# Gram triangles of 2048 batches: whole sets flipped ahead of their products, DVE empties every fourth bank of flips, the last turn inside PE's loop

## The chip, the cores and the metric

The kernel runs on one core of a Trainium2 chip. The metric is the device time of one execution in microseconds. PE is TensorE, DVE VectorE, ACT ScalarE, POOL GpSimd, SP SyncE, the engine that issues the DMA transfers here.

## The reference

```python
# x: r_dense_features, (2048, 64, 128) float32
_IU, _JU = np.triu_indices(64, k=1)
gram = jnp.einsum('bfd,bgd->bfg', x, x)
return gram[:, _IU, _JU]          # (2048, 2016) float32
```

For each batch the 64 rows of 128 numbers are multiplied with each other, and the part above the diagonal is stored, row by row. 67.11 MB are read and 16.52 MB written.

## The kernel before

**Tiling.** A set is 128 batches; there are 16 (SETS). A set has two halves (e = 0, 1), a half four quads (q), and one half of one quad, 16 batches, is a lot: 512 KB of x, so 8 lots a set. A load brings a lot as 8 tiles of 128 rows of x by 128. x_rows has room for 8 lots, so the load of a lot for the next set waits until PE has flipped the same lot of this one.

**Flips.** PE needs the 128 numbers of a row along the partitions, so it transposes each 128x128 tile through a matmul with the identity: a flip (line 177). Four flips fill one bank of PSUM; two banks are a lot, eight a half, 16 a set, 64 flips. flip_ps is a ring of four banks: bank n may be filled once bank n - 4 has been copied to x_flipped. ACT does all these copies (line 222): for the quads 0 and 1 of a half one bank at a time, 128x512, for the quads 2 and 3 both banks at once, 128x1024.

**Grams.** gram(s, e) multiplies a half: 64 batches, in 16 steps of four quads, each product on 32 columns of the array. Its wide part (line 187) has 128 products of 63 columns into wide_ps (two banks), its narrow part (line 194) 128 products of 31 columns into narrow_ps (one bank). DVE copies wide_ps (line 257, 128x1008) and ACT narrow_ps (line 231, 128x496) to columns[parity], one of two buffers by the set's parity. wide_ps and narrow_ps are single: a gram's wide part waits until the gram before it was copied.

**Order on PE.** The halves alternate: ahead of the loop flip(0, 0); a pass of the loop is flip(s, 1), gram(s, 0), flip(s + 1, 0), gram(s, 1), for s = 0 to 14; behind it, written out a second time, flip(15, 1), gram(15, 0), gram(15, 1). Each waits for semaphores that count copies.

**The triangle.** columns holds the products with the batches on the free dimension. DVE turns them with 32x32 transposes: corner (line 278, 128x992), then 15 pairs of narrow columns (line 269, two columns at once, 128x64) and a single one (line 282), then the 16 pairs of the squares (line 269 again). This is done one set late: body(s) of DVE is the copy of gram(s, 0), corner and rows of s - 1, the copy of gram(s, 1), squares of s - 1. After the last set corner, rows and squares of set 15 follow. POOL copies 31 pieces of the corner to triangles (line 122) after each corner; in the last set ACT takes 14 of them (line 245) and POOL 17.

**SP.** It waits, lot by lot, for the flips of a lot and issues the load of the next set's same lot (line 133). After the last lot of set s it waits for squares and POOL of set s - 2 and issues the store of that set (line 136, 1008 KB). Set 15 is stored in three parts.

**Program text.** ACT's and DVE's sets are bodies for two sets in a loop, with the first two and the last two sets written out (over_sets). POOL's and SP's are written out in full.

Of the kernel before, what the change touches and what calls it, by code (L numbers as in the profile page):

```python
# [5 lines left out]
def build_gram_triangle(nc, x, out):  # L6
# [4 lines left out]
    P = 128  # L11
# [32 lines left out]
    with ctx:  # L44
# [6 lines left out]
        def sem(name):  # L51
            return ctx.enter_context(nc.semaphore(name))
# [15 lines left out]
        flip_in_sbuf = sem("flip_in_sbuf")  # L68
        wide_in_psum = sem("wide_in_psum")
        narrow_in_psum = sem("narrow_in_psum")  # L70

# [22 lines left out]
        def last(s):  # L94
            return isinstance(s, int) and s == SETS - 1

        CORNERS = NARROW
        SQUARES = HALF // 2
# [66 lines left out]
        @block.tensor  # L165
        def _(pe):
            def flip(s, e):
                for q in range(QUADS):
                    pe.wait_ge(x_loaded[e * QUADS + q], (s + 1) * 16)
                    for i in range(BANKS):  # L170
                        n = (e * QUADS + q) * BANKS + i
                        if not (first(s) and n < RING):

                            pe.wait_ge(flip_in_sbuf, s * SET_BANKS + (n - RING + 1))
                        for j in range(i * PER_BANK, (i + 1) * PER_BANK):
                            at = (n % RING * PER_BANK + j % PER_BANK) * P
                            t = pe.transpose(flip_ps[:, at:at + P], x_rows[:, e * QUADS + q, j, :], ident[:, :])  # L177
                        t.then_inc(flip_in_psum, 1)

            def gram(s, e):  # L180
                at = x_flipped[:, e].rearrange("d q (b f) -> d q b f", f=F)
                pe.wait_ge(flip_in_sbuf, s * SET_BANKS + (e + 1) * HALF_BANKS)
                pe.wait_ge(wide_moved, s * HALVES + (e + 1))
                for p in range(LOT):
                    for q in range(QUADS):
                        rows = at[:, q, p, :]
                        m = pe.matmul(wide_ps[q * HALF:(q + 1) * HALF, p * F:p * F + WIDE],  # L187
                                      rows[:, HALF:], rows[:, :WIDE], start=True, stop=True)
                m.then_inc(wide_in_psum, 1)
                pe.wait_ge(narrow_moved, s * HALVES + (e + 1))  # L190
                for p in range(LOT):
                    for q in range(QUADS):
                        rows = at[:, q, p, :]
                        m = pe.matmul(narrow_ps[q * HALF:(q + 1) * HALF, p * HALF:p * HALF + NARROW],  # L194
                                      rows[:, :HALF], rows[:, :NARROW], start=True, stop=True)
                m.then_inc(narrow_in_psum, 1)


            pe.wait_ge(ident_ready, 1)
            flip(0, 0)  # L200
            with pe.Fori(0, SETS - 1) as s:
                flip(s, 1)
                gram(s, 0)
                flip(s + 1, 0)
                gram(s, 1)
            flip(SETS - 1, 1)
            gram(SETS - 1, 0)
            gram(SETS - 1, 1)

        @block.scalar  # L210
        def _(act):
            def flip_out(s, e):

                for q in range(QUADS):
                    for a, b in ((0, 1), (1, 2)) if q < 2 else ((0, 2),):
                        n = (e * QUADS + q) * BANKS + b
                        act.wait_ge(flip_in_psum, s * SET_BANKS + n)

                        flips = slice(a * PER_BANK, b * PER_BANK)
                        rows = x_flipped[:, e, q].rearrange("d (p j) -> d p j", j=FLIPS)  # L220
                        lot = flip_ps[:, :].rearrange("d (l j p) -> d l p j", j=FLIPS, p=P)[:, q % 2]
                        act.activation(rows[:, :, flips], lot[:, :, flips], ACT.Copy).then_inc(flip_in_sbuf, b - a)  # L222

            def narrow_out(s, parity, e):
                act.wait_ge(narrow_in_psum, s * HALVES + (e + 1))
# [14 lines left out]
            flip_out(0, 0)  # L240
# [6 lines left out]

        @block.vector
        def _(dve):
            def wide_out(s, parity, e):  # L250
                dve.wait_ge(wide_in_psum, s * HALVES + (e + 1))
# [3 lines left out]
                to = columns[parity][:, NARROW:, e * LOT:(e + 1) * LOT]  # L255
                products = wide_ps[:, :].rearrange("r (k c) -> r c k", c=F)[:, :WIDE, :]
                dve.tensor_copy(to, products).then_inc(wide_moved, 1)  # L257

            def place(c, of_wide):

# [10 lines left out]
            def corner_and_rows(s, parity):  # L271
                dve.wait_ge(wide_moved, (s + 1) * HALVES + 1)
                dve.wait_ge(narrow_moved, (s + 1) * HALVES + 1)
# [4 lines left out]
                dve.transpose(corner[parity][:, :, :], columns[parity][:, NARROW + HALF:, :]).then_inc(corner_turned, 1)  # L278
                for n in range(0, NARROW - 1, 2):
                    turn(parity, n, n + 1, place(n, False), place(n + 1, False))  # L280
                n = NARROW - 1
                dve.transpose(triangles[parity][:, place(n, False):place(n, False) + HALF], columns[parity][:, n, :])\  # L282
                    .then_inc(rows_turned, 1)

            def squares(s, parity):

                dve.wait_ge(rows_turned, s + 1)
                for c in range(0, HALF, 2):
                    turn(parity, NARROW + c, NARROW + c + 1, place(c, True), place(c + 1, True)).then_inc(squares_done, 1)
# [9 lines left out]
            dve.memset(triangles[0][:, :PAD], 0.0).then_inc(wide_moved, 1)  # L299
            dve.memset(triangles[1][:, :PAD], 0.0).then_inc(narrow_moved, 1)  # L300
            over_sets(dve, body)
            corner_and_rows(SETS - 1, 1)
            squares(SETS - 1, 1)


# [13 lines left out]
```

## Time and profile before

| what | before |
|---|---|
| time, median of 3 runs | 257.22 us (256.44 to 259.04) |
| time of the profiled execution | 256.88 us |
| its span, first to last instruction | 255.1 us |
| PE busy | 221.2 us, 87% |
| ACT busy | 150.2 us, 59% |
| DVE busy | 121.5 us, 48% |
| POOL busy | 67.4 us, 26% |
| DMA read and written | 67.11 MB and 16.52 MB, 328 GB/s over the span |
| mean granted clock of PE | 0.964 |

The profile is that of one execution. The span is what the traces show; the time of the execution is 1.8 us more. Busy time is a sum over the span and says nothing of whether an engine was waited for; the chain of waits does. "issue" as a releaser is idle time for which the profile shows nothing that the engine waited for. PE's weight loads are listed apart (PEld) and overlap the products. Products are pipelined, so that their listed times overlap; the distance between starts is their pace.

### The profile page before, as it was taken

The page shows a single profiled execution, that of the slowest core. Times are in us where ns is not written, and L with a number is a line of the kernel's source. Part 1 is how long each engine was busy: PE and PEld are TensorE (multiplying, and loading weights), DVE is VectorE, ACT ScalarE, POOL GpSimd, SP SyncE. Part 2 cuts the span into 40 slices and gives each one's busy share as a digit, 9 for nine tenths or more (in the row PEclk, how much of TensorE's full clock was granted, in tenths as well). Part 3 has the DMA queues.
Part 4 walks back from the last instruction along what each step waited for, and adds up shares of the span by engine and source line. Part 5 has one row for each costly group of instructions (what it writes and reads, how often), then busy time and mean ns, then how long its engine had stood idle before and what let it go on. Part 6 is the DMA issues. An engine that isn't in the chain of part 4 may idle for free.

```text
span 255.1 us, 20607 instructions
## 1 busy us (share of the span) xinstructions
PE 221.2 (87%) x9216; PEld 212.2 (83%) x9216; DVE 121.5 (48%) x562; ACT 150.2 (59%) x239; POOL 67.4 (26%) x488
## 2 busy tenths in 40 slices
PE   3957569999999999999999999999999999999410
PEld 3857569899998999999999999999999999998410
DVE  0010012636465656546363636565655546464584
ACT  3833326667776666666666677766666666666020
POOL 1000000606051422415060606051332406060611
PEclk9997959999999999999999999999999999999985
DMA  7997808889999999999999999999999999964034
GB/s 261 419 409 261 298 8 275 278 297 353 397 362 404 361 411 353 416 330 418 345 414 374 358 399 380 397 370 409 344 411 349 415 324 417 363 268 168 4 163 166
DMA packets 21041, 83.85 MB, mean 329 GB/s; under 512 B 2336, under 2 KB 2464, under 8 KB 21024
## 3 DMA queue, kind: packets, MB, share of 16 engines
q1 hardware_dynamic: 21024, 83.63, 86.8%
q8 instruction: 9, 0.15, 0.2%
q14 instruction: 8, 0.07, 0.1%
HBM read 67.11 MB, written 16.52 MB: 328 GB/s over the span
## 4 chain that ended last, share of the span: by engine, by line
PE 83%; issue 8%; DMA 4%; DVE 2%; SPq 1%; DVEq 0%
PE flip_ps L177 45%; PE wide_ps L187 24%; PE narrow_ps L194 14%; DMA x_rows<-x_dram 4%; DVE triangles L269 2%; SPq L133 1%; DVE corner L278 0%; DVEq L44 0%; DVE triangles L282 0%
## 5 line engine op out<-in xcount | busy, mean ns | idle before, releaser
L222 ACT ACTIVATE x_flipped<-flip_ps 128x512 f32<-128x512 f32 (+1 forms) x192 | 129.0, 743 | 18.7 <-PE flip_ps L177 18.4
L177 PE MATMUL flip_ps<-ident,x_rows 128*128 128x128 f32 x1024 | 123.8, 281 | 9.6 <-DMA x_rows<-x_dram 4.7
L177 PEld LDWEIGHTS flip_ps<-ident,x_rows 128*128 128x128 f32 x1024 | 115.9, 144 | 12.6 <-issue 10.9
L122 POOL COPY triangles<-corner 128x10 f32<-128x10 f32 (+30 forms) x482 | 66.7, 196 | 181.6 <-DVE corner L278 181.6
L257 DVE COPY columns<-wide_ps 128x1008 f32<-128x1008 f32 x32 | 38.6, 1207 | 128.4 <-PE wide_ps L187 128.4
L187 PE MATMUL wide_ps<-x_flipped 128*32 128x63 f32 x4096 | 63.4, 219 | 4.7 <-issue 4.7
L187 PEld LDWEIGHTS wide_ps<-x_flipped 128*32 128x32 f32 x4096 | 58.0, 110 | 10.2 <-issue 10.2
L269 DVE STREAM_TRANSPOSE triangles<-columns 128x64 f32<-128x64 f32 x496 | 65.7, 205 | 0.0
L231 ACT ACTIVATE columns<-narrow_ps 128x496 f32<-128x496 f32 x32 | 18.7, 584 | 78.3 <-PE narrow_ps L194 78.3
L194 PE MATMUL narrow_ps<-x_flipped 128*32 128x31 f32 x4096 | 43.2, 198 | 10.0 <-issue 10.0
L194 PEld LDWEIGHTS narrow_ps<-x_flipped 128*32 128x32 f32 x4096 | 40.8, 110 | 10.5 <-issue 10.5
L278 DVE STREAM_TRANSPOSE corner<-columns 128x992 f32<-128x992 f32 x16 | 19.2, 1202 | 0.9 <-issue 0.9
L282 DVE STREAM_TRANSPOSE triangles<-columns 128x32 f32<-128x32 f32 x16 | 2.7, 171 | 0.0
L245 ACT ACTIVATE triangles<-corner 128x31 f32<-128x31 f32 (+13 forms) x14 | 1.7, 209 | 1.3 <-DVE corner L278 1.3
L222 ACT ACT_TABLE_LOAD x1 | 1.3, 1283 | 0.7 <-PEq L313 0.7
L299 DVE MEMSET triangles<- 128x32 f32 x1 | 0.1, 85 | 0.8 <-PEq L313 0.8
L112 POOL TENSOR_SCALAR_AFFINE_SELECT ident<-ident 128x128 f32<-128x128 f32 x1 | 0.3, 292 | 0.2 <-POOL ident L110 0.2
L110 POOL MEMSET ident<- 128x128 f32 x1 | 0.2, 204 | 0.3 <-POOLq L313 0.3
L313 POOL MEMSET const-float32-0.0<- 128x1 f32 x1 | 0.1, 98 | 0.2 <-issue 0.2
L313 POOL MEMSET const-bfloat16-1.0<- 128x1 bf16 x1 | 0.1, 102 | 0.0
L313 POOL MEMSET const-uint8-127<- 128x1 uint8 x1 | 0.1, 102 | 0.0
L313 POOL MEMSET const-float32-1.0<- 128x1 f32 x1 | 0.1, 98 | 0.0
(1 smaller groups left out, 0.1 us busy)
## 6 DMA issues: line engine op xcount, KB each, us to landing
x_rows<-x_dram SPq DMA_DIRECT2D x128, 512.0 KB, 7.8
out_dram<-triangles SPq DMA_DIRECT2D x15, 1008.0 KB, 10.6
out_dram<-triangles SPq DMA_DIRECT2D x1, 444.0 KB, 2.5
out_dram<-triangles SPq DMA_DIRECT2D x1, 316.0 KB, 2.3
out_dram<-triangles SPq DMA_DIRECT2D x1, 248.0 KB, 2.5
```

Source lines behind the costliest of these rows:

```text
L122: m = pool.tensor_copy(*packed(parity, c))
L133: sp.dma_start(x_rows[:, n % LOTS], x_lots[s, e, q]).then_inc(x_loaded[n % LOTS], 16)
L177: t = pe.transpose(flip_ps[:, at:at + P], x_rows[:, e * QUADS + q, j, :], ident[:, :])
L187: m = pe.matmul(wide_ps[q * HALF:(q + 1) * HALF, p * F:p * F + WIDE], rows[:, HALF:], rows[:, :WIDE], start=True, stop=True)
L194: m = pe.matmul(narrow_ps[q * HALF:(q + 1) * HALF, p * HALF:p * HALF + NARROW], rows[:, :HALF], rows[:, :NARROW], start=True, stop=True)
L222: act.activation(rows[:, :, flips], lot[:, :, flips], ACT.Copy).then_inc(flip_in_sbuf, b - a)
L231: act.activation(to, products, ACT.Copy).then_inc(narrow_moved, 1)
L245: m = act.activation(*packed(1, c), ACT.Copy)
L257: dve.tensor_copy(to, products).then_inc(wide_moved, 1)
L269: return dve.transpose(to, rows)
L278: dve.transpose(corner[parity][:, :, :], columns[parity][:, NARROW + HALF:, :]).then_inc(corner_turned, 1)
L282: dve.transpose(triangles[parity][:, place(n, False):place(n, False) + HALF], columns[parity][:, n, :])\
```

## The change

PE flips 64 tiles, all of a set, and then does both grams of the set. Lot 0 of a set is flipped at the end of the pass before, the lots 1 to 7 at the start of the set's own pass; ahead of the loop stands only the flip of lot 0 of set 0. The loop has 16 passes and nothing behind it. So in the last pass PE flips a lot 0 of a set 16 that does not exist; SP issues one small load (one tile of lot 0, BEYOND = 1) that releases it, and nobody copies or uses its result.

Of each ring of four banks ACT copies three (one bank at a time) and DVE the fourth, so 12 and 4 a set. Two semaphores, flip_by_act and flip_by_dve, count them, in place of flip_in_sbuf.

The wide part of a gram has two halves of 64 products, each a bank of wide_ps, with its own wait and its own signal, and DVE copies each as 128x504.

DVE's body has another order: corner, rows and squares of set s - 1 stand between the four bank copies of set s, eight pairs between two of them; the wide copies of both grams of set s come last. The corner is turned in two transposes (16 and 15 columns), waits for the wide copies alone, and the rows wait for the narrow copies.

SP issues the store of set s - 1 after lot 7 of set s, where it was that of set s - 2.

```diff
+        def flips_of(n):
+            l, i = n // BANKS, n % BANKS
+            flips = slice(i * PER_BANK, (i + 1) * PER_BANK)
+            rows = x_flipped[:, l // QUADS, l % QUADS].rearrange("d (p j) -> d p j", j=FLIPS)
+            lot = flip_ps[:, :].rearrange("d (l j p) -> d l p j", j=FLIPS, p=P)[:, l % 2]
+            return rows[:, :, flips], lot[:, :, flips]
...
-                if e == 1 and q == 3 and s >= 2:
-
-                    store_set(s - 2)
-            store_set(SETS - 2)
+                elif n % LOTS < BEYOND:
+
+                    sp.wait_ge(flip_in_psum, (n + 1) * BANKS)
+                    sp.dma_start(x_rows[:, n % LOTS, 0, :], x_lots[s, e, q][:, 0, :]).then_inc(x_loaded[n % LOTS], 16)
+                if n % LOTS == LOTS - 1 and s >= 1:
+
+                    store_set(s - 1)
...
                         if not (first(s) and n < RING):
-
-                            pe.wait_ge(flip_in_sbuf, s * SET_BANKS + (n - RING + 1))
+                            if n % RING == RING - 1:
+                                pe.wait_ge(flip_by_dve, s * DVE_BANKS + n // RING)
+                            else:
+                                pe.wait_ge(flip_by_act, s * ACT_BANKS + ((n // RING - 1) * (RING - 1) + n % RING + 1))
...
-                pe.wait_ge(flip_in_sbuf, s * SET_BANKS + (e + 1) * HALF_BANKS)
-                pe.wait_ge(wide_moved, s * HALVES + (e + 1))
-                for p in range(LOT):
...
+                pe.wait_ge(flip_by_act, s * ACT_BANKS + (e + 1) * (ACT_BANKS // HALVES))
+                pe.wait_ge(flip_by_dve, s * DVE_BANKS + (e + 1) * (DVE_BANKS // HALVES))
+                for i in range(WIDE_BANKS):
+                    pe.wait_ge(wide_moved, s * (HALVES * WIDE_BANKS) + (e * WIDE_BANKS + i + 1))
+                    for p in range(i * LOT // WIDE_BANKS, (i + 1) * LOT // WIDE_BANKS):
...
             pe.wait_ge(ident_ready, 1)
-            flip(0, 0)
-            with pe.Fori(0, SETS - 1) as s:
-                flip(s, 1)
+            flip(0, range(0, 1))
+            with pe.Fori(0, SETS) as s:
+                flip(s, range(1, LOTS))
                 gram(s, 0)
-                flip(s + 1, 0)
                 gram(s, 1)
-            flip(SETS - 1, 1)
-            gram(SETS - 1, 0)
-            gram(SETS - 1, 1)
+                flip(s + 1, range(0, 1))
...
             def body(s, parity):
-                flip_out(s, 1)
+                for n in range(SET_BANKS):
+                    if n % RING < RING - 1:
+                        flip_out(s, n)
                 narrow_out(s, parity, 0)
-                if not last(s):
-                    flip_out(s + 1, 0)
                 narrow_out(s, parity, 1)
...
             def body(s, parity):
+
+                before = not first(s)
+                if before:
+                    corner_out(s - 1, 1 - parity)
+                    rows_out(s - 1, 1 - parity, range(0, 6))
+                flip_out(s, 3)
+                if before:
+                    rows_out(s - 1, 1 - parity, range(6, 14))
+                flip_out(s, 7)
+                if before:
+                    rows_out(s - 1, 1 - parity, range(14, 16))
+                    squares(s - 1, 1 - parity, range(0, 6))
+                flip_out(s, 11)
+                if before:
+                    squares(s - 1, 1 - parity, range(6, 14))
+                flip_out(s, 15)
+                if before:
+                    squares(s - 1, 1 - parity, range(14, 16))
                 wide_out(s, parity, 0)
-                if not first(s):
-                    corner_and_rows(s - 1, 1 - parity)
                 wide_out(s, parity, 1)
-                if not first(s):
-                    squares(s - 1, 1 - parity)
```

## Rows read from the trace of the kernel before

**Rows 1.** The page: chain of waits by engine, PE's clock and DMA rate in 40 slices

```profile
PE 83%; issue 8%; DMA 4%; DVE 2%; SPq 1%; DVEq 0%
...
PEclk9997959999999999999999999999999999999985
...
GB/s 261 419 409 261 298 8 275 278 297 353 397 362 404 361 411 353 416 330 418 345 414 374 358 399 380 397 370 409 344 411 349 415 324 417 363 268 168 4 163 166
```

**Rows 2.** Timeline of weight loads, 105.9 to 120 us: start, us, what, count, idle before

```profile
105.94 3.48 PEld L177 LDWEIGHTS flip_ps<-ident,x_rows 128*128 128x128 f32 x32 [0.42 <-issue]
109.59 1.81 PEld L187 LDWEIGHTS wide_ps<-x_flipped 128*32 128x32 f32 x128 [0.17 <-issue]
111.32 1.25 PEld L194 LDWEIGHTS narrow_ps<-x_flipped 128*32 128x32 f32 x128
112.60 3.48 PEld L177 LDWEIGHTS flip_ps<-ident,x_rows 128*128 128x128 f32 x32
...
119.64 0.42 PEld L177 LDWEIGHTS flip_ps<-ident,x_rows 128*128 128x128 f32 x4 [0.42 <-issue]
```

**Rows 3.** Timeline of PE, 10 to 51.5 us

```profile
20.72 1.11 PE L194 MATMUL narrow_ps<-x_flipped 128*32 128x31 f32 x104 [4.00 <-issue]
21.76 5.30 PE L177 MATMUL flip_ps<-ident,x_rows 128*128 128x128 f32 x32
26.99 1.84 PE L187 MATMUL wide_ps<-x_flipped 128*32 128x63 f32 x115
31.49 0.36 PE L187 MATMUL wide_ps<-x_flipped 128*32 128x63 f32 x11 [2.66 <-issue]
...
35.22 0.43 PE L194 MATMUL narrow_ps<-x_flipped 128*32 128x31 f32 x13 [1.86 <-issue]
...
51.09 0.65 PE L177 MATMUL flip_ps<-ident,x_rows 128*128 128x128 f32 x4 [0.46 <-issue]
```

**Rows 4.** Timeline of PE, 228 to 250 us

```profile
237.35 0.63 PE L194 MATMUL narrow_ps<-x_flipped 128*32 128x31 f32 x48 [2.02 <-issue]
...
241.18 0.88 PE L187 MATMUL wide_ps<-x_flipped 128*32 128x63 f32 x49 [2.04 <-issue]
...
244.91 0.63 PE L194 MATMUL narrow_ps<-x_flipped 128*32 128x31 f32 x49 [2.16 <-issue]
```

**Rows 5.** DMA queues (packets, MB, share): the span's q8, then 60 to 228 us

```profile
q8 instruction: 9, 0.15, 0.2%
...
q1 hardware_dynamic: 15749, 63.89, 99.7%
q14 instruction: 6, 0.05, 0.1%
```

**Rows 6.** Landing of line 133's loads: whole span, 93 to 105, 133 to 146.5 us

```profile
DMA to landing us min/median/max: 3.3/7.8/10.4
...
DMA to landing us min/median/max: 4.7/6.4/7.6
...
DMA to landing us min/median/max: 6.2/9.0/10.4
```

**Rows 7.** Timeline of ACT, 105.9 to 120 us

```profile
105.67 0.58 ACT L231 ACTIVATE columns<-narrow_ps 128x496 f32<-128x496 f32 x1 [1.90 <-PE narrow_ps L194]
106.64 2.07 ACT L222 ACTIVATE x_flipped<-flip_ps 128x512 f32<-128x512 f32 x4 [0.38 <-PE flip_ps L177]
```

**Rows 8.** The page, costliest groups: busy us, mean ns of one, idle before

```profile
L257 DVE COPY columns<-wide_ps 128x1008 f32<-128x1008 f32 x32 | 38.6, 1207 | 128.4 <-PE wide_ps L187 128.4
```

**Rows 9.** Timeline of DVE, 225 to 256 us

```profile
243.24 2.13 DVE L269 STREAM_TRANSPOSE triangles<-columns 128x64 f32<-128x64 f32 x16
246.26 1.21 DVE L278 STREAM_TRANSPOSE corner<-columns 128x992 f32<-128x992 f32 x1 [0.88 <-issue]
...
249.50 2.14 DVE L269 STREAM_TRANSPOSE triangles<-columns 128x64 f32<-128x64 f32 x16
```

More of the change, by code:

```diff
@@ L67, in build_gram_triangle @@
         flip_in_psum = sem("flip_in_psum")
-        flip_in_sbuf = sem("flip_in_sbuf")
+        flip_by_act = sem("flip_by_act")
+        flip_by_dve = sem("flip_by_dve")
         wide_in_psum = sem("wide_in_psum")
@@ L95, in last @@
             return isinstance(s, int) and s == SETS - 1
+        BEYOND = 1
         CORNERS = NARROW
+        ACT_BANKS = SET_BANKS // RING * (RING - 1)
+        DVE_BANKS = SET_BANKS // RING
+        WIDE_BANKS = 2
         SQUARES = HALF // 2
@@ L181, in gram @@
                 at = x_flipped[:, e].rearrange("d q (b f) -> d q b f", f=F)
-                pe.wait_ge(flip_in_sbuf, s * SET_BANKS + (e + 1) * HALF_BANKS)
-                pe.wait_ge(wide_moved, s * HALVES + (e + 1))
-                for p in range(LOT):
[L185 to L189, printed above, removed]
+                pe.wait_ge(flip_by_act, s * ACT_BANKS + (e + 1) * (ACT_BANKS // HALVES))
[3 more added lines that the diff above has]
+                    for p in range(i * LOT // WIDE_BANKS, (i + 1) * LOT // WIDE_BANKS):
+                        for q in range(QUADS):
+                            rows = at[:, q, p, :]
+                            m = pe.matmul(wide_ps[q * HALF:(q + 1) * HALF, p * F:p * F + WIDE],
+                                          rows[:, HALF:], rows[:, :WIDE], start=True, stop=True)
+                    m.then_inc(wide_in_psum, 1)
                 pe.wait_ge(narrow_moved, s * HALVES + (e + 1))
@@ L199, in _, with flip_out @@
             pe.wait_ge(ident_ready, 1)
-            flip(0, 0)
-            with pe.Fori(0, SETS - 1) as s:
-                flip(s, 1)
+            flip(0, range(0, 1))
+            with pe.Fori(0, SETS) as s:
+                flip(s, range(1, LOTS))
                 gram(s, 0)
-                flip(s + 1, 0)
                 gram(s, 1)
-            flip(SETS - 1, 1)
-            gram(SETS - 1, 0)
-            gram(SETS - 1, 1)
+                flip(s + 1, range(0, 1))
         @block.scalar
         def _(act):
[L212 to L222, printed above, removed]
+            def flip_out(s, n):
+                act.wait_ge(flip_in_psum, s * SET_BANKS + (n + 1))
+                act.activation(*flips_of(n), ACT.Copy).then_inc(flip_by_act, 1)
             def narrow_out(s, parity, e):
@@ L249, in _, with flip_out @@
         def _(dve):
+            def flip_out(s, n):
+                dve.wait_ge(flip_in_psum, s * SET_BANKS + (n + 1))
+                dve.tensor_copy(*flips_of(n)).then_inc(flip_by_dve, 1)
             def wide_out(s, parity, e):
-                dve.wait_ge(wide_in_psum, s * HALVES + (e + 1))
                 if e == 0 and not (isinstance(s, int) and s < 2):
                     dve.wait_ge(squares_done, (s - 1) * SQUARES)
-                to = columns[parity][:, NARROW:, e * LOT:(e + 1) * LOT]
-                products = wide_ps[:, :].rearrange("r (k c) -> r c k", c=F)[:, :WIDE, :]
-                dve.tensor_copy(to, products).then_inc(wide_moved, 1)
+                for i in range(WIDE_BANKS):
+                    dve.wait_ge(wide_in_psum, s * (HALVES * WIDE_BANKS) + (e * WIDE_BANKS + i + 1))
+                    part = LOT // WIDE_BANKS
+                    at = e * LOT + i * part
+                    products = wide_ps[:, i * BANK:(i + 1) * BANK].rearrange("r (k c) -> r c k", c=F)[:, :WIDE, :]
+                    dve.tensor_copy(columns[parity][:, NARROW:, at:at + part], products).then_inc(wide_moved, 1)
             def place(c, of_wide):
@@ L269, in turn, with corner_out @@
                 return dve.transpose(to, rows)
-            def corner_and_rows(s, parity):
-                dve.wait_ge(wide_moved, (s + 1) * HALVES + 1)
-                dve.wait_ge(narrow_moved, (s + 1) * HALVES + 1)
+            def corner_out(s, parity):
+                dve.wait_ge(wide_moved, (s + 1) * (HALVES * WIDE_BANKS) + 2)
                 if not (isinstance(s, int) and s < 2):
@@ L277, in corner_and_rows @@
                     dve.wait_ge(stored[parity], (s - parity) * (16 // 2))
[L278 to L289, printed above, removed]
-            def body(s, parity):
+                cols = columns[parity][:, NARROW + HALF:, :]
+                for a, b in ((0, HALF // 2), (HALF // 2, HALF - 1)):
+                    t = dve.transpose(corner[parity][:, a:b, :], cols[:, a:b, :])
@@ new lines, in corner_out, with rows_out @@
+                t.then_inc(corner_turned, 1)
+            def rows_out(s, parity, pairs):
+                for i in pairs:
+                    n = 2 * i
+                    if n == 0:
+                        dve.wait_ge(narrow_moved, (s + 1) * HALVES + 1)
+                    if n < NARROW - 1:
+                        turn(parity, n, n + 1, place(n, False), place(n + 1, False))
+                    else:
+                        dve.transpose(triangles[parity][:, place(n, False):place(n, False) + HALF],
+                                      columns[parity][:, n, :]).then_inc(rows_turned, 1)
@@ new lines, in squares @@
+            def squares(s, parity, pairs):
+                for i in pairs:
+                    c = 2 * i
+                    if c == 0:
+                        dve.wait_ge(rows_turned, s + 1)
+                    turn(parity, NARROW + c, NARROW + c + 1, place(c, True), place(c + 1, True))\
+                        .then_inc(squares_done, 1)
+            def body(s, parity):
+                before = not first(s)
[15 more added lines that the diff above has]
+                    squares(s - 1, 1 - parity, range(14, 16))
@@ L303, in _ @@
-            squares(SETS - 1, 1)
+            corner_out(SETS - 1, 1)
+            rows_out(SETS - 1, 1, range(16))
+            squares(SETS - 1, 1, range(16))
 def kernel(r_dense_features):
```

14 lines of the change are left out of this document (6 added, 8 removed).

## The prediction

> **What bounds the kernel now.** I read the chain of waits first: 83% of the span is PE and 8% is "issue", time in which PE waited for nothing that the profile shows [rows 1]. So the question is what PE does, and where the issue time sits. One pass of PE's loop [rows 2] answers the first: weight loads start at 105.94 and again at 119.64, so a pass takes 13.70 us. In it 32 flips take 3.66 us from the first weight load to the first wide one and a gram (128 wide, 128 narrow products) 3.01 us, twice; the rest, 0.4 us, is the loop's branch (0.42 idle at 119.64). PE waits for no other engine there: waits for x are the 4% of DMA in the chain, the first loads. The issue time sits at the two ends: in the first pass PE stops for 4.00, 2.66 and 1.86 us [rows 3], after the loop for 2.02, 2.04 and 2.16 us [rows 4].
>
> Those stops come at even distances. Between the first two lie 104 + 32 + 115 = 251 pairs of weight load and product, with register instructions among them. 24 narrow pairs of the first gram, its 128 wide ones and 64 flips came before: 216. Up to the loop's end there are 64 + 256 + 32 + 256 = 608, and behind the third stop 13 are left, so 608 - 13 - 251 - 216 = 128 lie between second and third. After the loop it is 48 narrow and 79 wide (128 less the 49 behind the next stop), one record missing of 128. A pair is two instructions, so each stop is at a boundary of 256 instructions, and the page has 9 packets on an instruction queue of 0.15 MB together, 16 KB each, or 64 bytes an instruction [rows 5]. From 60 to 228 us that queue has no packet and PE no stop: 12 passes run without one fetch [rows 5]. So code is fetched once, going forward; the loop's is kept, and the three stops at the end are the code written out behind the loop.
>
> DMA is the close second. It moved 63.89 MB in 168 us, 380 GB/s, against 409 to 419 where only x was read [rows 1, 5]; its share of busy time is 99.7%. A load of 512 KB takes 0.524 MB / 0.414 = 1.27 us of all queues. Landing after issue is at most 7.6 us around 98 us and 10.4 us around 140 us [rows 6]: still less than the 12.8 us (13.70 less a lot's own 0.87) until the lot is wanted.
>
> **The change, part by part.**
>
> (1) The last turn becomes a pass of the loop. The stops of 2.02, 2.04 and 2.16 us fall away: -6.2. The eight flips added behind the last pass (0.9 us) write a set that nobody waits for; the work that hides them is DVE's end. The small extra load of SP is issued in the last set, where DMA is nearly idle. The Trainium skill (Runtime: NRT & Kernel Launch, Instruction fetch mechanics) says the opposite of keeping: prefetch is purely sequential, and a taken branch outside the two-page window costs a fetch stall, so that unrolling is preferred. The trace disagrees with that for this loop, as the empty queue shows [rows 5]; by the rule the three stops would come back in the last pass and the total would be 6.2 us more than by the rows.
>
> (2) PE's order F, F, G, G in place of F, G, F, G. Each set now has one edge from flips to gram instead of two. The row of an edge: 0.17 us idle of the weight loads [rows 2]. 15 sets: -2.6 us. It could be nothing, were the same time lost at the edge from gram 0 to gram 1, which the trace does not show; the nearest edge, wide to narrow, has no idle [rows 2]. Added waits (two counters instead of one, a second wait in each wide part): the bank waits inside 32 flips cost nothing visible (32 in 3.48 us, 0.109 each), nor does the wait ahead of the narrow part. I take 0; the upper bound is 0.17 us each, twice a set, +5.1. The branch now follows flips: it costs 0.4 as before, or is partly hidden behind their slower pace, down to -0.2 a set (-3).
>
> (3) Emptying. A bank is four flips, 0.44 us; a ring of four 1.74. ACT now has three banks a ring: four in a row took 2.07, 0.52 each [rows 7], so 1.55. Behind the narrow copy (0.58 us [rows 7]) it begins late by about half a microsecond and gains 0.2 per ring; a bank is wanted again 1.3 us after its last flip. Hidden. DVE's fourth bank is 128x512. The trace has no such copy: from below half of the 128x1008 one, 0.60; from above all of it, 1.21 [rows 8]. DVE's transposes run at a pace of 0.13 with 64 elements (16 in 2.13) and 1.21 with 992 [rows 9], so 1.16 ns an element and 0.06 fixed: 0.65 for 512. I take 0.68, near the half, since a copy that waited does not overlap its neighbour. The eight turns put between two such copies take 8 x 0.13 = 1.04; together 1.7 in a ring of 1.74. Tight, but each copy may also be late: DVE can begin 0.25 after the last flip (first flip at 105.95, ACT starts at 106.64 after 0.44 of flips [rows 2, 7]), PE wants the bank 1.31 after it, so 0.37 is spare once a set. Per set DVE gets 2 x 0.15 (two more wide copies, 0.68 twice for 1.21) + 4 x 0.68 = 3.0 us on top of the 7.6 of before (two copies and a corner of 1.21 each, 31 pairs and one single turn at 0.13): 10.6 of 13.5. The wide copies of gram 0 are ready 1.3 and 2.1 us after its start, PE needs them at 3.0 and 3.9: hidden. Nothing for PE.
>
> (4) The start. Up to the first stop the order is the same. The second block of code used to be fetched while 32 flips ran; now the 104 narrow products are followed by gram 1, so that block is wanted at 22.1 and I place it at 25.1, a new stop of 3.0. The next one took 3.8 us from stop to stop at the end, where DMA was idle (237.35 to 241.18 [rows 4]); so 28.9, a stop of 2.1. Then 104 narrow products: gram 1 of set 0 ends at 30.0. The pass now ends after 584 pairs, not 608. The last boundary lay 13 pairs ahead of 608, so the third stop, 1.86 us, is just missed, if fewer than some 20 register instructions are added. Next come 64 flips, 7.0 + 0.4, and the two grams of set 1, 6.0 + 0.2. PE's clock: the slice of 19 to 25.5 us has 0.7 and that of 32 to 38 has 0.5 of full speed, 1.2 GHz for part of it, behind the stops [rows 1]; 32 flips took 5.30 us behind the first stop [rows 3], where 3.66 is the rule. For the flips behind the new stops I take one such loss, 1.5. Gram 1 of set 1 ends at 45.1. Before it ended at 51.09 - 0.4 = 50.7 [rows 3], with 3.5 us of set 2's flips done: 47.2 comparable. So -2.1. Bounds: +3.5 with the third stop still there (+1.9), the second loss of clock (+1.6) and a fetch as slow as the 4.0 us one (+2); -3.5 with no clock loss.
>
> (5) The end. Before, DVE ran 16 turns of set 14 (243.24) and then waited for the narrow copy: corner at 246.26, 0.7 us after PE's last product (244.91 + 0.63 = 245.54), squares done at 251.64, 6.1 us after it [rows 4, 9]. Now set 14 is done during the flips, and the corner waits only for the wide copy, which ends 0.2 before PE does. Corner 1.13, rows 2.1, squares 2.1: 5.2 after PE. -0.9. The rows wait for ACT's narrow copy, 0.6 after PE, inside the corner's time. The last stores follow as before; POOL's and ACT's packing starts with the corner, 0.9 earlier too, and is not in the chain of before; rows and squares hide it.
>
> (6) SP. The store of set s - 1 follows lot 7 of set s, one set earlier than before. Its waits: squares of s - 1 end about 0.9 after that flip, POOL's packing follows the corner, which is done 7 us ahead of that, and has all this time. Queued behind it is only the load for lot 0, some 6 us later. A last load now has 13 stores ahead of it, not 12: part of the DMA rival.
>
> Sum on the profiled execution: 255.1 - 6.2 - 2.6 - 2.1 - 0.9 = 243.3 of span. Around the span lie 256.88 - 255.1 = 1.8, so 245.1; the median is 0.3 above that execution (257.22): 245.4, rounded to 245.
>
> **The rivals.**
>
> *DMA becomes the bound.* For: 99.7% busy, and between 98 and 140 us landing grew by 2.8 us in three passes [rows 6], 0.9 a pass, so a pass of DMA can be 14.6. Against: that growth stopped, and a burst of eight loads leaves room. Lot 0's load lands 3.3 after issue when idle [rows 6], the eight follow at 1.27, and the last lands 5.8 after its issue where 12.6 are allowed: 6.8 to spare. With 14.6 in all 14 passes DMA falls back 15.4, 8.6 more than the spare: 254. At 14.2, 248. It would show as PE flips waiting for x.
>
> *DVE late with the fourth bank (the slower side).* At a copy of 1.21, no cheaper than the wide one, a ring takes 2.25, late by 0.5, three rings a set, less 0.37: 1.1 a set, 15 sets +17: 262. It decides from about 1.1 us on, where the loss reaches 12. Against: the rows of three sizes all follow the elements.
>
> *Code is not kept across the last turn.* The stops of 6.2 return at the end: 251.5. The empty queue speaks against it [rows 5]. It is the case in which the change doesn't do what it says. What the Trainium skill says in the section named above would give this time.
>
> **How the numbers follow.** Forecast 0.76, DMA 0.11, DVE 0.08, code 0.05. The forecast's own range: 240.5 (start -3.5 and the branch hidden) to 249.5 (start +1, half the added waits). To hold 8 in 10 the range reaches to the code case, 251.5; outside are DVE, half of DMA and a little of the forecast's ends. About 1% (2.6 us) is what a measurement here can tell from none. Faster by more: 0.76 + 0.05 + 0.08 of DMA = 0.89; within: 0.02 of DMA and 0.03 of DVE = 0.05; slower 0.06.
>
> **What would show it.** The timeline of PE: no stop after 60 us, and the last gram's end 8.7 us ahead of the span's end; weight loads of a pass 13.5 apart; one idle of 0.17 a pass; stops of 4.0, 3.0 and 2.1 and no fourth in the first. DVE's copies of 128x512 at 0.68. Waits: none of PE for DVE, ACT or x after 50 us. I am wrong if PE's flips wait for DVE's bank or for x, or if the first pass ends after 35 us.

## The result and the profile after

| | before | after |
|---|---|---|
| median of 4 runs each | 257.90 us (256.44 to 259.04) | 239.66 us (239.45 to 240.72) |
| profiled execution | 256.88 us | 240.72 us |
| its span | 255.1 us | 238.9 us |

The ratio is 0.930, 95% interval 0.925 to 0.935: faster, and by more than forecast. 245 us was predicted with 240.5 as the low end; the median lies 0.8 us below that end. On the spans the forecast was 243.3, the trace has 238.9. The medians differ by 18.2 us, the two profiled executions by 16.2: the profiled one of before was 1.0 us shorter than its median, that of after 1.1 us longer than its own (the other runs took 239.45 to 239.77). The traces account for the 16.2.

The page of the changed kernel: busy time, PE's clock, the instruction queue, the chain by engine, and the two new groups of DVE copies (busy us, mean ns of one, idle before).

```profile
PE 219.0 (92%) x9224; PEld 212.3 (89%) x9224; DVE 174.7 (73%) x674; ACT 123.1 (52%) x239; POOL 67.9 (28%) x488
...
PEclk9997589999999999999999999999999999999997
...
q8 instruction: 4, 0.07, 0.1%
...
PE 87%; DMA 4%; issue 3%; DVE 3%; SPq 1%; ACT 0%; DVEq 0%
...
L276 DVE COPY columns<-wide_ps 128x504 f32<-128x504 f32 x64 | 43.7, 683 | 40.7 <-PE wide_ps L209 39.2
L265 DVE COPY x_flipped<-flip_ps 128x512 f32<-128x512 f32 x64 | 43.9, 686 | 15.9 <-PE flip_ps L197 13.6
```

"issue" in the chain went from 8% [rows 1] to 3%. The instruction queue has 4 packets, not 9 [rows 5]. DVE is busy 73% instead of 48%, and PE never waits for it.

One pass on PE, as in [rows 2]: the timeline of weight loads from 100 to 130 us.

```profile
104.72 1.81 PEld L209 LDWEIGHTS wide_ps<-x_flipped 128*32 128x32 f32 x128 [0.17 <-ACT x_flipped L236]
106.45 1.24 PEld L216 LDWEIGHTS narrow_ps<-x_flipped 128*32 128x32 f32 x128
107.82 1.84 PEld L209 LDWEIGHTS wide_ps<-x_flipped 128*32 128x32 f32 x128
109.55 1.26 PEld L216 LDWEIGHTS narrow_ps<-x_flipped 128*32 128x32 f32 x128
110.86 6.97 PEld L197 LDWEIGHTS flip_ps<-ident,x_rows 128*128 128x128 f32 x64
118.00 1.81 PEld L209 LDWEIGHTS wide_ps<-x_flipped 128*32 128x32 f32 x128 [0.17 <-ACT x_flipped L236]
```

A pass takes 118.00 - 104.72 = 13.28 us, or 13.27 as the mean of twelve (flips begin at 44.49 and at 203.77), where it was 13.70. The row to look at is the one of 64 flips: they include the loop's branch, behind the eighth, and still run in 6.97 us, 0.109 each. There is no idle time for the branch at all. From its first weight load to what follows, gram 0 takes 3.10 and gram 1 3.04 where 3.01 was the rule, so the edge between the grams costs 0.09 more and the next 0.03 more.

The start, as in [rows 3], from the timeline of PE from 10 to 45 us:

```profile
15.62 1.97 PE L209 MATMUL wide_ps<-x_flipped 128*32 128x63 f32 x128
17.40 0.36 PE L216 MATMUL narrow_ps<-x_flipped 128*32 128x31 f32 x22
21.58 1.70 PE L216 MATMUL narrow_ps<-x_flipped 128*32 128x31 f32 x106 [3.82 <-issue]
23.12 0.84 PE L209 MATMUL wide_ps<-x_flipped 128*32 128x63 f32 x20
25.61 3.05 PE L209 MATMUL wide_ps<-x_flipped 128*32 128x63 f32 x106 [1.65 <-issue]
...
29.59 1.68 PE L216 MATMUL narrow_ps<-x_flipped 128*32 128x31 f32 x108 [0.61 <-issue]
31.20 7.21 PE L197 MATMUL flip_ps<-ident,x_rows 128*128 128x128 f32 x64
```

Three stops, 3.82, 1.65 and 0.61, 126 to 128 products apart (106 + 20, then 106 + 22), and no fourth. The third is short because the products ahead of it were slow: 106 wide ones took 3.05 us where 1.6 is the rule; from stop to stop it is 4.03 and 3.98. From the end of the first stop to the end of set 0's products PE's granted clock was 0.50, the 1.2 GHz level; PE had stood for 3.82 us before. The 64 flips behind them run at full pace. The stretch (us, busy time and count of PE, weight loads, DVE, ACT and POOL, then the granted clock, DMA's busy share and GB/s):

```profile
21.58:31.20 9.62, 7.36 (x362) 6.95 (x362) 2.64 (x4) 0.58 (x1) 0.35 (x3) 0.50 0.20 77
```

The end, as in [rows 9], from the timeline of DVE; PE's last narrow product ends at 230.39:

```profile
230.05 1.27 DVE L298 STREAM_TRANSPOSE corner<-columns 128x512 f32<-128x512 f32 x2
231.25 1.98 DVE L288 STREAM_TRANSPOSE triangles<-columns 128x64 f32<-128x64 f32 x15
...
233.35 2.14 DVE L288 STREAM_TRANSPOSE triangles<-columns 128x64 f32<-128x64 f32 x16
```

The corner now starts before PE ends. From PE's last product to the end of the span it is 8.5 us, and was 9.6.

### The profile page after: what moved, and what is told of

Same layout as the page of the kernel before. It is cut to its first block, busy times and chain, and to the rows that moved or that the text cites. A ratio compares the mean times of both kernels' runs of the same rounds, so it can differ in the third digit from the quotient of the medians.

```text
span 238.9 us, 20824 instructions
## 1 busy us (share of the span) xinstructions
PE 219.0 (92%) x9224; PEld 212.3 (89%) x9224; DVE 174.7 (73%) x674; ACT 123.1 (52%) x239; POOL 67.9 (28%) x488
## 4 chain that ended last, share of the span: by engine, by line
PE 87%; DMA 4%; issue 3%; DVE 3%; SPq 1%; ACT 0%; DVEq 0%
PE flip_ps L197 46%; PE wide_ps L209 27%; PE narrow_ps L216 15%; DMA x_rows<-x_dram 4%; DVE triangles L288 2%; SPq L147 1%; DVE corner L298 1%; DVE columns L276 0%; ACT x_flipped L236 0%; DVEq L44 0%; DVE triangles L309 0%
## 5 line engine op out<-in xcount | busy, mean ns | idle before, releaser
L197 PE MATMUL flip_ps<-ident,x_rows 128*128 128x128 f32 x1032 | 119.1, 276 | 5.8 <-DMA x_rows<-x_dram 5.2
L197 PEld LDWEIGHTS flip_ps<-ident,x_rows 128*128 128x128 f32 x1032 | 113.7, 141 | 7.8 <-issue 5.4
L236 ACT ACTIVATE x_flipped<-flip_ps 128x512 f32<-128x512 f32 x192 | 101.4, 599 | 14.8 <-PE flip_ps L197 14.7
L288 DVE STREAM_TRANSPOSE triangles<-columns 128x64 f32<-128x64 f32 x496 | 72.4, 209 | 1.7 <-ACT columns L245 1.1
L276 DVE COPY columns<-wide_ps 128x504 f32<-128x504 f32 x64 | 43.7, 683 | 40.7 <-PE wide_ps L209 39.2
L209 PE MATMUL wide_ps<-x_flipped 128*32 128x63 f32 x4096 | 65.0, 222 | 2.2 <-issue 1.6
L209 PEld LDWEIGHTS wide_ps<-x_flipped 128*32 128x32 f32 x4096 | 60.0, 112 | 6.4 <-ACT x_flipped L236 2.5
L265 DVE COPY x_flipped<-flip_ps 128x512 f32<-128x512 f32 x64 | 43.9, 686 | 15.9 <-PE flip_ps L197 13.6
L216 PEld LDWEIGHTS narrow_ps<-x_flipped 128*32 128x32 f32 x4096 | 41.6, 111 | 4.7 <-issue 4.7
L298 DVE STREAM_TRANSPOSE corner<-columns 128x512 f32<-128x512 f32 (+1 forms) x32 | 20.3, 673 | 1.7
```

The costliest lines, as they stand in the source:

```text
L197: t = pe.transpose(flip_ps[:, at:at + P], x_rows[:, l, j, :], ident[:, :])
L236: act.activation(*flips_of(n), ACT.Copy).then_inc(flip_by_act, 1)
L265: dve.tensor_copy(*flips_of(n)).then_inc(flip_by_dve, 1)
L276: dve.tensor_copy(columns[parity][:, NARROW:, at:at + part], products).then_inc(wide_moved, 1)
L298: t = dve.transpose(corner[parity][:, a:b, :], cols[:, a:b, :])
```

## The experiments

The theory after the result: PE's sequencer runs ahead of the array while flips are queued, so what stands in the instruction stream behind flips (a branch, register work, a wait already met) is free, while behind the short products of a gram each such instruction shows. The rival: the gain per pass comes from the order, both grams in a row. Besides, the stops at the ends and DVE's part were to be priced. All comparisons are of medians; a pass is read from the timeline of weight loads.

### Fewer waits on PE, and the branch moved: fewer_waits, branch_after_gram, branch_after_one_flip

fewer_waits drops waits on PE that another wait already holds: those of gram 1 for the copied flips, and those of a set's first four flip banks. In exchange DVE waits once for ACT's copies ahead of the wide copy of gram 0 (the last two lines).

```diff
-                        if not (first(s) and n < RING):
+                        if n >= RING:
...
                 at = x_flipped[:, e].rearrange("d q (b f) -> d q b f", f=F)
-                pe.wait_ge(flip_by_act, s * ACT_BANKS + (e + 1) * (ACT_BANKS // HALVES))
-                pe.wait_ge(flip_by_dve, s * DVE_BANKS + (e + 1) * (DVE_BANKS // HALVES))
+                if e == 0:
+                    pe.wait_ge(flip_by_act, s * ACT_BANKS + (e + 1) * (ACT_BANKS // HALVES))
+                    pe.wait_ge(flip_by_dve, s * DVE_BANKS + (e + 1) * (DVE_BANKS // HALVES))
...
             def wide_out(s, parity, e):
+                if e == 0:
+                    dve.wait_ge(flip_by_act, (s + 1) * ACT_BANKS)
```

> The changed kernel with fewer waits on PE. DVE waits once for ACT's twelve banks ahead of the wide copy of gram 0, so gram 1 needs only its wait for that copy (two waits less at the edge from gram 0 to gram 1), and the waits for the four first banks of a set go, since gram 1's wait holds them already. If a wait behind short products costs what the trace of the changed kernel shows (from the last narrow product at 107.615 to the first wide weight load at 107.818, with the three waits at 107.650, 107.742 and 107.818), a pass falls from 13.27 to about 13.1 and the span from 238.9 to about 236.5. Rival: the gap belongs to the change of tile, the pass stays 13.27 and the time is the same.

branch_after_gram is this kernel with `flip(s, 0, 64)` at the start of the pass and none at its end; branch_after_one_flip has one flip at the end and 63 at the start:

> As fewer_waits, but all 64 flips of a set stand at the start of its pass, so the loop's branch follows a gram as in the kernel before. Theory: the 0.4 us of the branch is hidden only because flips are queued behind which it runs; a pass is 0.35 to 0.4 us longer than in fewer_waits, the idle of 0.42 ahead of the first weight load of a pass is back, and the time is 5 to 6 us more (less 0.9 or nothing for the flips left out at the end). Rival: the gain of the pass comes from having both grams in a row; then the pass stays that of fewer_waits.

> As fewer_waits, but one flip only, not eight, stands ahead of the branch. If the flips queued on PE hide the branch, one flip of 0.11 us hides at most 0.11 to 0.16 of some 0.4: a pass 0.25 to 0.3 longer than in fewer_waits, +3.5 to +4.5 us. If it is enough that the flips stand at both sides of the branch, whatever their number, the pass equals that of fewer_waits.

Measured: fewer_waits 235.61 us, branch_after_gram 240.02, branch_after_one_flip 239.54. Weight loads of one pass, first fewer_waits, then branch_after_gram, then branch_after_one_flip:

```profile
108.13 6.97 PEld L197 LDWEIGHTS flip_ps<-ident,x_rows 128*128 128x128 f32 x64
115.27 1.81 PEld L210 LDWEIGHTS wide_ps<-x_flipped 128*32 128x32 f32 x128 [0.17 <-ACT x_flipped L237]
...
121.14 2.93 PEld L197 LDWEIGHTS flip_ps<-ident,x_rows 128*128 128x128 f32 x27
```

```profile
110.30 6.97 PEld L195 LDWEIGHTS flip_ps<-ident,x_rows 128*128 128x128 f32 x64 [0.32 <-issue]
117.44 1.81 PEld L209 LDWEIGHTS wide_ps<-x_flipped 128*32 128x32 f32 x128 [0.17 <-ACT x_flipped L234]
...
123.59 0.53 PEld L195 LDWEIGHTS flip_ps<-ident,x_rows 128*128 128x128 f32 x5 [0.32 <-issue]
```

```profile
109.92 0.14 PEld L195 LDWEIGHTS flip_ps<-ident,x_rows 128*128 128x128 f32 x1
110.27 6.86 PEld L195 LDWEIGHTS flip_ps<-ident,x_rows 128*128 128x128 f32 x63 [0.21 <-issue]
...
123.17 0.14 PEld L195 LDWEIGHTS flip_ps<-ident,x_rows 128*128 128x128 f32 x1
```

The means of twelve passes are 13.01, 13.29 and 13.27 (the pass shown of the last is 13.25). The idle time ahead of the flips is back with the branch behind a gram, and the order of PE's work, all flips of a set and then both grams, is the same in all three: the rival falls. It came a little short of the 0.35 to 0.4 expected, 0.28 a pass: the bank wait behind the branch is gone here, and with it one register instruction, and the idle is 0.32 where [rows 2] have 0.42. One flip hides 0.02 on average, not the 0.11 expected at most.

The waits gave 0.26 a pass (13.27 to 13.01), more than the 0.17 expected: the edge between the grams went from 3.10 to 2.87, the other from 3.04 to 3.00. The medians: 239.66 to 235.61. The ratio to before is 0.916 (0.911 to 0.920), apart from the 0.925 to 0.935 of the changed kernel. **This version beats both.**

### How many flips it takes: branch_after_four_flips

> As fewer_waits, with four flips, 0.44 us of PE, ahead of the branch. The branch and what follows it cost 0.28 a pass behind a gram (branch_after_gram against fewer_waits) and 0.24 behind one flip. If what counts is the work queued on PE when the branch is met, four flips hide it all: a pass of 13.01, the time of fewer_waits. If eight are needed, a pass is 0.1 to 0.2 longer, +1.5 to +3 us.

235.78 us, a pass of 13.01 (flips begin at 108.82 and 121.83): four flips, 0.44 us, hide it all. The time is that of two runs. The trace of the changed kernel shows where the branch is met. Instructions of line 226, the loop, on PE's sequencer from 105 to 115 us (duration in ns, then the start):

```profile
L226 PEldq COMPARE_BRANCH  x1: 215/215/215, 111.1 to 111.1; - x1
L226 PEldq FUSED_REGOPS  x1: 50/50/50, 111.4 to 111.4; - x1
```

The eight flips ahead of it begin at 110.86 and last to 110.86 + 8 x 0.109 = 111.73. The branch begins at 111.1, behind the start of the third, and is over with its register work at 111.4 to 111.5, before the flips run out.

### The branch alone, in the kernel before: before_branch_in_flips

```diff
-            def flip(s, e):
-                for q in range(QUADS):
+            def flip(s, e, quads=range(4)):
+                for q in quads:
...
             flip(0, 0)
+            flip(0, 1, range(0, 1))
             with pe.Fori(0, SETS - 1) as s:
-                flip(s, 1)
+                flip(s, 1, range(1, 4))
                 gram(s, 0)
                 flip(s + 1, 0)
                 gram(s, 1)
-            flip(SETS - 1, 1)
+                flip(s + 1, 1, range(0, 1))
+            flip(SETS - 1, 1, range(1, 4))
```

> The kernel before with one edit: its loop is turned so that the branch falls behind the first eight flips of the second half of a set; the order of PE's work is unchanged. Theory: the branch's 0.4 us is hidden behind queued flips here too, 0.3 to 0.38 a pass in 14 passes, the pass 13.70 becomes 13.32 to 13.4 and the time falls by 4 to 5.5 us. Rival: the hiding needs the changed order of grams; then no change within 1 us.

252.57 us against 257.67, ratio 0.979 (0.973 to 0.985): 5.1 us less, as expected; the interval lies clear of 1, though not wholly beyond 2%. Its weight loads, to be held against [rows 2]:

```profile
105.39 3.48 PEld L177 LDWEIGHTS flip_ps<-ident,x_rows 128*128 128x128 f32 x32
109.04 1.81 PEld L187 LDWEIGHTS wide_ps<-x_flipped 128*32 128x32 f32 x128 [0.17 <-issue]
110.77 1.24 PEld L194 LDWEIGHTS narrow_ps<-x_flipped 128*32 128x32 f32 x128
112.05 3.48 PEld L177 LDWEIGHTS flip_ps<-ident,x_rows 128*128 128x128 f32 x32
...
118.71 3.48 PEld L177 LDWEIGHTS flip_ps<-ident,x_rows 128*128 128x128 f32 x32
```

A pass is 118.71 - 105.39 = 13.32, where it was 13.70: 0.38 less, with PE's order untouched. The changed kernel's 13.27 is only 0.05 below that, so of its 0.43 a pass the branch makes 0.38. The other 0.05 is what the removed edge gave (0.17) less what the two longer edges took back (0.09 + 0.03).

### The end: last_turn_written_out

```diff
-            with pe.Fori(0, SETS) as s:
+            with pe.Fori(0, SETS - 1) as s:
                 flip(s, range(1, LOTS))
                 gram(s, 0)
                 gram(s, 1)
                 flip(s + 1, range(0, 1))
+            flip(SETS - 1, range(1, LOTS))
+            gram(SETS - 1, 0)
+            gram(SETS - 1, 1)
```

> The changed kernel with the last set behind the loop, written out a second time, and the loop with 15 passes. If new code is fetched in blocks of 256 instructions that the end has to wait for, PE stops three times for about 2.0 to 2.2 us behind the loop, the end is 6 us later (+6.2 by the forecast), and the page shows four more packets of 16 KB on the instruction queue. Rival: with F, F, G, G other stops are hidden behind the 56 flips and only two remain, +4.

The run also sets BEYOND to 0, so SP's small extra load is left out.

Its timeline of PE behind the loop, and its instruction queue:

```profile
227.66 0.65 PE L216 MATMUL narrow_ps<-x_flipped 128*32 128x31 f32 x51 [1.70 <-issue]
...
231.23 0.91 PE L209 MATMUL wide_ps<-x_flipped 128*32 128x63 f32 x50 [1.78 <-issue]
...
234.69 0.65 PE L216 MATMUL narrow_ps<-x_flipped 128*32 128x31 f32 x51 [1.84 <-issue]
```

```profile
q8 instruction: 9, 0.15, 0.2%
```

Three stops, 5.3 us in sum where 6.2 was expected, 128 products apart, and five packets more than in the changed kernel where four were expected. The spans are 243.7 against 238.9, and this run's start was 0.9 better (set 2's flips begin at 43.56, not 44.49), so the written-out turn costs 5.7 by the spans. The medians say more, 248.38 against 239.66: 8.7. The profiled execution was the shortest of its runs (245.50; the others 248.23 to 248.98). Why unprofiled runs pay 3 us more there is open.

### DVE's fourth bank and the wide halves: act_empties_all, one_wide_copy

In act_empties_all ACT copies all sixteen banks, one at a time, and PE waits for flip_by_act alone; one_wide_copy has WIDE_BANKS = 1.

> The changed kernel, but ACT empties all sixteen banks of a set, one at a time, and DVE none. ACT's pace is 0.52 us a bank, PE fills one in 0.436; behind the narrow copy ACT's first bank ends about 1.2 us into the flips, so bank 15 can start at about 1.3 + 11 x 0.52 = 7.0 where it starts at 6.5 now: 0.4 to 0.6 a pass, +6 to +9 us, with waits of PE's flips for ACT in the profile. Rival: the ring of four banks covers it, no change; then DVE's part in the change is worth nothing.

> The changed kernel with the wide products of a gram in one part again: one wait on PE and one copy of 128x1008 on DVE. The copy of gram 0 can start 2.14 us after the gram does and takes 1.21, so it ends 3.35 after, where gram 1 wants wide_ps at 3.10: 0.25 to 0.4 a pass, +4 to +6 us, less the 0.03 of the wait inside a gram. Rival: without a second wait the gram is quicker and gives this back; no change.

Weight loads of act_empties_all, then of one_wide_copy:

```profile
96.40 7.15 PEld L194 LDWEIGHTS flip_ps<-ident,x_rows 128*128 128x128 f32 x64
103.72 1.81 PEld L205 LDWEIGHTS wide_ps<-x_flipped 128*32 128x32 f32 x128 [0.17 <-issue]
...
106.73 1.81 PEld L205 LDWEIGHTS wide_ps<-x_flipped 128*32 128x32 f32 x128
```

```profile
107.11 1.25 PEld L216 LDWEIGHTS narrow_ps<-x_flipped 128*32 128x32 f32 x128
108.75 1.81 PEld L209 LDWEIGHTS wide_ps<-x_flipped 128*32 128x32 f32 x128 [0.39 <-DVE columns L276]
```

act_empties_all: 240.73 us, a pass of 13.35. The flips take 7.32 to the first wide load, 0.18 more than 7.14; gram 0 takes 3.01 and not 3.10, with one counter less to wait for. So DVE's bank is worth 0.18 a pass in the flips and 0.08 in the pass as a whole, far from the 0.4 to 0.6 expected (the run also leaves out the waits of a set's first four banks, which stand where waits are not free, so the two are not quite alike): ACT's sixteen copies began within 97.1 to 104.3, 0.48 apart and not 0.52, and the ring lends the rest. one_wide_copy: 244.07 us, +4.4, a pass of 13.53: PE waits 0.39 for DVE at the second gram. This one came as expected; splitting the wide copy is what lets two grams follow each other without a wait.

### How near DMA is: one_more_load_a_set, stores_cut

> The changed kernel with one more load of 512 KB in each set but the last, into a buffer that nobody reads (it adds traffic, all else is the same). A load takes DMA 1.27 us. If DMA has the room that PE's freedom from waits for x suggests (12.6 us of pure transfer in a pass of 13.27), a pass becomes 13.9, +8 us; if DMA is full already, as its 101% say, a pass becomes 14.5, +17 us; if there is more than 1.3 us of room, no change.

> The changed kernel, of whose sets 0 to 14 only the first 63 of 2016 columns are stored: 15.5 MB of writes are left out. one_more_load_a_set ran at 14.41 a pass, so DMA's own time in the changed kernel is about 13.1 of 13.27. If PE still bounds the changed kernel, a pass stays 13.27 and the time is within 1 us of it; if DMA is already what sets the pass, it falls by some tenths of a microsecond and the time by 2 us or more.

one_more_load_a_set: 252.59 us (two runs), passes of 14.4 once its backlog has grown (flips begin at 126.80, 141.22, 155.65, 170.06). Its chain of waits, by engine, and its waits of PE:

```profile
DMA 51%; PE 40%; issue 4%; DVE 2%; ACT 1%; SPq 1%; DVEq 0%
```

```profile
PE flip_ps L203 <- DMA x_rows<-x_dram: 8.2, 23, 4.1
```

So DMA's own time for what the changed kernel moves is 14.41 - 1.27 = 13.1 a pass, an estimate from the two rows: near the upper of the two cases. stores_cut, whose output is incomplete by what it leaves out: 239.82 us (two runs) and a pass still of 13.27 (flips at 110.17 and 123.44), with 321 GB/s from 60 to 215 us:

```profile
60.00:215.00 155.00, 154.52 (x6753) 151.07 (x6755) 127.02 (x493) 87.01 (x164) 50.13 (x361) 1.00 0.87 321
```

PE bounds the changed kernel, with 0.1 or 0.2 us a pass to spare. fewer_waits, at 13.01, is past that and builds a backlog. Its loads from issue to landing, at 54 to 67 us and at 197 to 210 us:

```profile
DMA to landing us min/median/max: 4.9/6.5/8.5
DMA to landing us min/median/max: 6.1/7.6/9.6
```

The median grows by 1.1 us in eleven passes, 0.1 a pass, so DMA's own time is 13.1 by this too; in the changed kernel it goes from 7.1 to 7.3 over the same passes. PE of fewer_waits still waits for no x after the start. A further gain on PE would run into DMA.

### The stops at the start: loads_held_for_code

```diff
+                if n == 1:
+                    sp.wait_ge(wide_in_psum, 2)
                 if n + LOTS < SETS * LOTS:
```

> As fewer_waits, and SP holds back the loads of set 1 from lot 1 on until the wide products of set 0's first gram are done, so that DMA is empty when PE stops for its third block of code. If packets of x in front of the code make the first stop 3.9 us long, it falls to the 1.7 to 2.0 us seen at the end of last_turn_written_out, where DMA was idle, and the start gains up to 2 us, of which the later loads (eight of 1.27 us from about 17 us on, all landed by 30) may take some back in the second stop. Rival: the stop is the fetch's own delay, it stays 3.9 us, and the held loads cost 0 to 3 us because set 1's flips then wait for x.

237.88 us, 2.3 more than fewer_waits. PE at the start, fewer_waits and then this kernel:

```profile
20.67 1.65 PE L217 MATMUL narrow_ps<-x_flipped 128*32 128x31 f32 x105 [3.87 <-issue]
...
25.23 3.04 PE L210 MATMUL wide_ps<-x_flipped 128*32 128x63 f32 x105 [2.32 <-issue]
...
28.84 1.30 PE L217 MATMUL narrow_ps<-x_flipped 128*32 128x31 f32 x106 [0.34 <-issue]
```

```profile
18.50 1.06 PE L219 MATMUL narrow_ps<-x_flipped 128*32 128x31 f32 x103 [1.13 <-issue]
...
25.53 3.04 PE L212 MATMUL wide_ps<-x_flipped 128*32 128x63 f32 x105 [5.61 <-issue]
...
30.23 1.11 PE L219 MATMUL narrow_ps<-x_flipped 128*32 128x31 f32 x106 [1.43 <-issue]
```

The first stop fell from 3.87 (DMA busy 1.01) to 1.13 (0.27) with the loads held: x's packets did stand in the code's way. But the held loads, let go together at about 17 us, stood in the way of the next block, and that stop became 5.61 (DMA busy 0.97). In sum 8.2 instead of 6.5. The rival that the first stop is all the fetch's own delay falls. PE waited for no x behind the first gram; the loss came from the second stop.

A stop is only what is left over when a block's products are done. From the end of one stop to the end of the next the record is more even: 3.57 and 3.46 us behind the loop of last_turn_written_out, with DMA busy 0.04 and 0.02; 3.83 and 3.73 in [rows 4] with 0.02; 3.98 with 0.01 and 4.03 with 0.45 in the changed kernel; in fewer_waits 3.61 with 0.02 and 4.56 with 0.47; here 4.70 with 0.62 and 7.03 with 0.96. One stop does not fit simply: the first behind the loop of last_turn_written_out was 1.70 with DMA 0.97 busy; it has no earlier stop to count from, and why it was short is open.

## Why the prediction was right or wrong

**(1) The last turn in the loop, -6.2.** Right in kind: the stops are gone, the instruction queue has no packet behind 60 us, and written out again they cost 5.3 in the trace. In size, what is left of the 16.2 us of the spans after the parts below (6.0, 2.7, 1.1) is 6.4; last_turn_written_out has 5.7 by the spans and 8.7 by the medians. The loop's code, fetched once, served all 16 passes. The Trainium skill (Runtime: NRT & Kernel Launch, Instruction fetch mechanics) prefers full unrolling; here the unrolled turn was the dear one, 5.3 us. Its rule taken at its word would also ask for fetches in every pass, not only in the last as I priced it; neither trace shows one from 60 us to the end of the loop.

**(2) The pass, -2.6. This is the step that failed.** I wrote that the branch "costs 0.4 as before, or is partly hidden behind their slower pace, down to -0.2 a set (-3)". It is hidden whole: 0.38 a pass (before_branch_in_flips), x 14 = -5.3, where the sum had 0 and its bound -3. The row of before had both halves of the answer. [rows 2] have 0.42 idle ahead of the flips, behind products 0.01 apart, and 32 flips at an even 0.109 with waits and register work among them. I read the second as "a wait is free" instead of "whatever stands behind flips is free", and set the bound at half of a row that I had no reason to halve. The other half of this step was mis-sized as well: the edge removed gave 0.17, as written, but the added waits, taken at 0, were not free behind products 0.01 us apart. The two edges behind a gram are 0.12 a pass longer than before, and fewer_waits, which drops some of these waits and the first banks' too, gets 0.26 back. So the pass gave 0.43 x 14 = 6.0 instead of 2.6.

**(3) Emptying, 0.** Right: DVE's copy takes 0.686 where 0.68 was worked out, and PE waits for none. How much the fourth bank was needed is another matter: without it the flips of a pass take only 0.18 longer.

**(4) The start, -2.1.** Measured: gram 1 of set 1 ends, and the next flips begin, at 44.50; 47.2 was the comparable time of before, so -2.7. Within the bounds, but by other terms, so the near hit is in part luck: x came 1.0 later (the first gram starts at 15.62, not 14.57); the stops were 6.1 and not 9.1 in sum; set 0's products took 9.5 us outside the stops where the forecast had 6.3, as the clock was at 0.50 for them from the first stop on, and not for the flips; set 1 took 13.3 and not 15.1, without the 1.5 set down for its flips. In sum -0.6 against the 45.1 forecast. That there was no fourth stop came as worked out.

**(5) The end, -0.9.** Measured 9.56 - 8.51 = -1.05.

**(6) SP and the rivals.** DMA did not become the bound, but stood 0.1 to 0.2 us a pass away; the estimate of 14.6 for a bad pass was too dark: DMA's own time is 13.1, and the loads issued from 138 to 145 us landed within 9.3 us. DVE late: excluded by 0.686. Code not kept: excluded by the empty queue.

The sum of the forecast was 243.3 of span; -3.4 from the pass, -0.6 from the start, -0.2 at each end give 238.9. The low end of the range allowed 3 of the branch's 5.3 us and 1.4 more from the start, and nothing for executions faster than the profiled one. That one, 240.72, is just inside the range; the median is 1.1 lower. Its start may be why: last_turn_written_out, the same code up to there, began set 2's flips 0.9 earlier. No trace of a faster execution of this kernel shows it.

## What to carry to other kernels

Put the branch of a loop, its register work and waits that are met anyway behind the longest instructions of the engine, not behind its shortest: four flips of 0.109 us hid a branch that cost 0.28 to 0.38 behind products 0.01 apart. Drop waits that another wait already holds where short instructions surround them (0.26 a pass here). When an engine's stops lie at even distances in its instruction count, look at the instruction queue: here they were code fetches, and a turn taken out of the written-out part and put into the loop bought them back (9 packets became 4).

## What the runs showed of the hardware that I had not expected

- The sequencer of PE met the loop's branch while five of the eight flips ahead of it had still to start, some 0.6 us before they ran out. With one flip ahead 0.02 us was hidden, with four everything.
- A block of code of 16 KB stopped PE for 1.13 us with the loads held (DMA busy 0.27), 1.70 to 1.84 behind the loop, 3.87 behind a full queue of loads, and 5.61 behind seven loads released together. From one stop's end to the next it is 3.5 to 4.0 us with DMA idle (busy 0.04 at most) and 7.0 with DMA 0.96 busy.
- At 14.4 us a pass with one more load, DMA is the bound: PE's flips wait for x 23 times, and the chain is 51% DMA. Worked back, DMA needs 13.1 us for a pass of the changed kernel.
